# Tile offsets in rows of four words, and the fourth quad's z moved between the weighted sums, in a two-layer GATv2 kernel

### Which function is being tuned?

```python
xl = (x @ wl + bl).reshape(N, H, C)          # N, D, H, C = 12500, 128, 4, 32
xr = (x @ wr + br).reshape(N, H, C)
e = leaky_relu(xl[src] + xr[dst], 0.2)
alpha = einsum('ehc,hc->eh', e, att)
amax = segment_max(alpha, dst, num_segments=N)
ex = exp(alpha - amax[dst])
denom = segment_sum(ex, dst, num_segments=N)
a = ex / (denom[dst] + 1e-16)
out = segment_sum(xl[src] * a[:, :, None], dst, num_segments=N).reshape(N, H * C) + bias
```

### Which lines change?

The rows of tile offsets in SBUF now start at a multiple of four words: the buffer is moved to such an address, each of its two halves takes 20 words (`ROOM`) in place of 17 (`SLOT`), and PE's offsets are stored without the leading zero, so that PE reads words 0 to 15 of a row in place of 1 to 16 and DVE words 0 to 16 of its own. `upto` shares the columns of `running` to make room. On PE the old group's weighted sums begin without the fourth quad's `sum_z`, which now comes after the fourth of eight `weigh` calls, and its `score` after the seventh in place of the fourth. ACT copies the second half of the selection matrices before it splits the fourth quad. DVE scans the scores after fold 13 in place of 9, and makes `last` after fold 14 in place of 11 (folds counted from 0).

```diff
+ROOM = 20
@@ class Area
+    def align(self):
+
+        self.at = -(-self.at // 4) * 4
@@ prepare
-            link(nc.vector.tensor_scalar(trow[0:1, 1:STEPS + 1], tiles_b[0:1, :], float(3 * D), None, ALU.mult))
+            link(nc.vector.tensor_scalar(trow[0:1, 0:STEPS], tiles_b[0:1, :], float(3 * D), None, ALU.mult))
@@ edges
-        offs = [area.take(2 * SLOT, I32) for _ in range(RING)]
+        area.align()
+        offs = [area.take(2 * ROOM, I32) for _ in range(RING)]
...
-        upto = area.take(H * SLOT)
+        upto = running[:, 0:H * SLOT]
@@ load, on SyncE
-                sp.dma_start(offs[b][0:1, :].rearrange("p (w s) -> p w s", w=2),
+                sp.dma_start(offs[b][0:1, :].rearrange("p (w s) -> p w s", w=2)[:, :, 0:SLOT],
@@ load_tiles, on PE
-                    offs[b][0:1, 1:SLOT], engines=(PE,), min_val=0,
+                    offs[b][0:1, 0:G], engines=(PE,), min_val=0,
@@ body, on PE
                 if new:
-                    sum_z(g, r, b, 3, tiles)
                     score(g, 2)
                     turn_sel(g, b, 1)
                 for p in range(G // 2):
                     if old:
                         weigh(h, c, p)
                     if new and p == 3:
+                        sum_z(g, r, b, 3, tiles)
+                    if new and p == 6:
                         score(g, 3)
@@ body, on ACT
                 if new:
+                    keep_sel(g, b, 1)
                     part_z(g, 3)
-                    keep_sel(g, b, 1)
@@ body, on DVE
-                        offs[c][0:1, SLOT:2 * SLOT], engines=(DVE,), min_val=0, max_val=(TILES - 1) * W,
+                        offs[c][0:1, ROOM:ROOM + SLOT], engines=(DVE,), min_val=0, max_val=(TILES - 1) * W,
...
-                    if new and s == 9:
+                    if new and s == 13:
...
-                    if new and s == 11:
+                    if new and s == 14:
```

### Where does the old version spend its time?

How to read it: one execution, slowest core, us unless ns; L and a number is a source line. 1 busy time by engine, 2 the same in 40 slices (tenths; PEclk the granted TensorE clock), 3 DMA queues, 4 the chain that set the end, 5 groups by cost and what they waited for, 6 DMA issues and landing times. The chain is left out here.

```text
span 5577.4 us, 151061 instructions
## 1 busy us (share of the span) xinstructions
PE 4073.2 (73%) x46396; PEld 3276.5 (59%) x46396; DVE 3275.9 (59%) x10737; ACT 1720.7 (31%) x3302; POOL 3503.9 (63%) x3462
## 2 busy tenths in 40 slices
PE   3677777777777777777867777777777777777777
PEld 2465566666655666665655666666666655566555
DVE  6555555555555555555755555555555555555578
ACT  1333333333333333332323333333333333333233
POOL 1676666666676676661447676666666666676421
PEclk9888888888888888888988888888888888888889
DMA  3322222222222222220012222222222222222211
GB/s 111 90 74 71 72 72 71 72 75 71 71 72 72 72 72 71 75 68 15 23 42 78 72 72 72 72 72 73 74 71 72 72 72 72 72 72 72 51 46 53
DMA packets 218192, 382.13 MB, mean 69 GB/s; under 512 B 64798, under 2 KB 133803, under 8 KB 217963
## 3 DMA queue, kind: packets, MB, share of 16 engines
q0 software_dynamic: 108912, 226.44, 16.2%
q1 hardware_dynamic: 109052, 153.49, 8.4%
HBM read 359.12 MB, written 20.57 MB: 68 GB/s over the span
## 5 line engine op out<-in xcount | busy, mean ns | idle before, releaser
L516 POOL DMA_INDIRECT work<-xl_table,work x3328 | 3294.7, 990 | 1418.8 <-issue 971.1
L550 PE MATMUL e_z<-ident,work 128*128 128x128 f32 x3328 | 1177.2, 354 | 936.5 <-issue 883.9
L552 PE MATMUL e_z<-work,xr 128*128 128x128 bf16 x9984 | 1405.1, 264 | 0.0
L552 PEld LDWEIGHTS e_z<-work,xr 128*128 x9984 | 1129.1, 123 | 158.3 <-issue 0.2
L577 PE MATMUL e_o<-work 128*128 128x132 f32 x6656 | 1079.7, 296 | 184.0 <-DVE sums L783 108.7
L550 PEld LDWEIGHTS e_z<-ident,work 128*128 128x128 f32 x3328 | 599.9, 180 | 1026.5 <-issue 944.1
L783 DVE TENSOR_TENSOR sums<-sums,e_o 128x132 f32 x3328 | 963.3, 289 | 388.2 <-PE e_o L577 95.6
L652 ACT ACTIVATE work<-e_z 128x512 f32<-128x512 f32 x832 | 497.3, 598 | 2110.7 <-PE e_z L552 2070.6
L577 PEld LDWEIGHTS e_o<-work 128*128 128x128 f32 x6656 | 844.4, 190 | 393.7 <-DVE sums L783 376.9
L727 DVE TENSOR_REDUCE work<-e_small 128x80 f32<-128x240 f32 x208 | 84.9, 408 | 1336.3 <-PE e_small L602 738.5
L564 PE MATMUL e_scores<-work,att 128*32 128x128 f32 x13312 | 564.3, 289 | 0.1
(11 more groups left out here) (122 smaller groups left out, 3500.8 us busy)
## 6 DMA issues: line engine op xcount, KB each, us to landing
work<-node_rows SPq DMA_DIRECT2D x208, 512.0 KB, 3.9
work<-xl_table,work POOLq DMA_INDIRECT x3328
work<-flag_rows SPq DMA_DIRECT2D x832, 16.0 KB
work<-in_xT SPq DMA_DIRECT2D x14, 448.0 KB, 3.8
xl_table<-work POOLq DMA_DIRECT2D x14, 448.0 KB, 3.5
xl_table<-work SPq DMA_DIRECT2D x14, 448.0 KB, 3.0
work<-in_x SPq DMA_DIRECT2D x14, 448.0 KB, 4.1
out<-work SPq DMA_DIRECT2D x14, 448.0 KB, 3.0
```

Of the source, the lines that this page charges most:

```text
L516: nc.gpsimd.indirect_dma_start(out=xg[b][:, s, 0:D], out_offset=None, in_=xl_table, in_offset=bass.IndirectOffsetOnAxis(ap=idx[b][:, s:s + ...
L550: nc.tensor.matmul(zs, xg[b][:, s, 0:D], ident[:, :], is_transpose=True, start=True, stop=False)
L552: last_i = nc.tensor.matmul(zs, m["xr3"][:, bass.ds(tiles[s] + i * D, D)], selT[b][:, s, :], start=False, stop=(i == 2))
```

### How fast was the old version?

| quantity | value |
|---|---|
| time, median of 3 runs | 5573.6 us (5571.23 to 5574.54) |
| the profiled execution: time, span | 5579.1 us, 5577.4 us |
| granted TensorE clock, mean | 0.858 of full speed |
| PE busy | 4073.2 us, 73% |
| GpSimd (POOL) busy | 3503.9 us, 63% |
| DVE busy | 3275.9 us, 59% |
| ACT busy | 1720.7 us, 31% |

### Did it help?

Change in run time: -5.5%.

| kernel | time, median | range | runs |
|---|---|---|---|
| before | 5573.9 us | 5571.2 to 5574.5 | 4 |
| after | 5268.4 us | 5267.0 to 5271.2 | 4 |

The ratio is 0.9453, 95% interval 0.9437 to 0.947: 305.5 us less, 1.47 us for each of the 208 group iterations. Lines 516, 550, 552, 577, 584, 723, 727, 783, 800 and 808 of before are 522, 556, 558, 583, 590, 730, 734, 790, 807 and 815 of after.

The account below looks back on a forecast made before the run. The prediction took the group chain as the bound: 23.1 + 1.1 - 3.4 = 20.8 us, with GpSimd's gathers (20.5 us) then taking over. At 20.9 us a group, 458 us off gave 5130 us, range 5060 to 5750.

Parts of the forecast that it names:

- The aligned rows decide: PE's offset read before z: aligned rows cut 3.4 us a group, outweighing 1.1 us for later `last`; chain 20.8 us.
- Four words in one read, 4 x 0.29 = 1.2 us in place of 4.63, so 3.4 us less: PE's gap after the transpose: 16 aligned words cost 1.2 us in place of 4.63, so 3.4 us less a group.
- DVE's read of 17 words shrinks alike: DVE's 6.69 us gap before its reduction (L727), taken as reading 17 words, shrinks as PE's does.
- Three folds ahead of `last` cost 1.1 us a group: DVE's `last` after fold 14 in place of 11: three folds at 0.37 us each lengthen the chain by 1.1 us.
- GpSimd becomes the bound, 20.9 us a group: GpSimd's gathers allow no less than 20.5 us a group, the chain falls to 20.8; 20.9 us counted on.
- The total: Whole kernel: 208 group iterations each 2.2 us shorter, 458 us off, rounded to 5130 us with some new gather waits.
- The start of the sum: Group iteration before the change: 600/26 = 23.1 us, from 26 scans of L800 in 600 us.
- The way to the other side: Offset reads stay word by word, gap stays, folds ahead of `last` cost 190 us: about 5760 us; slower given 0.31.

### Why was the prediction right, and where its sum was off?

The change made the kernel 5.5% faster, 5573.9 to 5268.4 us. The cause is the layout of the tile offsets: with the aligned rows alone the kernel took 5125.7 us, 445 us less than before. The new places of DVE's scan and of `last` gave about a third of that back: with the aligned rows and these two places alone it took 5266.4 us, 141 us more. The new order on PE and ACT costs and gains nothing that shows: with it and the aligned rows, but DVE's old places, the kernel took 5115.2 us.

- *The aligned rows decide.* Right. PE loads 16 offsets into registers, by one load instruction a group in every kernel here, before it can start z. That load took 3.80 us (median of 208) with the rows of before, which start one or three words past a multiple of four words of the buffer, and 3.81 us with rows moved to two words past one (that kernel took 5790.0 us); it took 1.11 us with rows at a multiple of four. The buffer itself began at a multiple of four words before the change too, so `align` moves nothing; the halves of 20 words and the dropped zero do it.
- *Four words in one read, 4 x 0.29 = 1.2 us in place of 4.63, so 3.4 us less.* Here the sum was off most: it took PE's whole gap between the transpose of `last` and z for the read. The read alone is 3.80 us, 0.24 us a word, and about 0.5 us of the gap is other instructions of PE that are not counted as busy, which stayed; the mean gap went from 4.30 to 1.60 us, so 2.70 us less. The 4.63 us are also the longest of a cycle of three groups. The prediction said that the trace does not show the read; it does, under the line of the load. That four words come in one read fits the 1.11 us, and DVE's aligned load of 17 words, 0.24 us longer than PE's of 16, fits it as well. At the slow starts, however, 17 words on DVE took only 0.02 us longer than 16 on PE, which a read of one word after another at one price would not give; how the words are fetched stays open.
- The Trainium skill, "Runtime: NRT & Kernel Launch", section "Instruction fetch mechanics", gives about 200 ns a register, in bulk too; by the page's section "Terms" these are loads from HBM. The rows here lie in SBUF, and no run here times a load from HBM, so none can test it; for SBUF this case has 3.80/16 = 0.24 us a register at the slow starts and 1.11/16 = 0.07 us at the quick one.
- *DVE's read of 17 words shrinks alike.* Right, from 3.83 to 1.34 us, but of little weight, since DVE waits for PE's picks of the maxima after it. With DVE's row alone one word off the read took 3.83 us again and the kernel 5295.9 us, 27 us more. The prediction took DVE's 6.69 us of idle time for that read; the last 3 us of them were the wait for the picks.
- *Three folds ahead of `last` cost 1.1 us a group.* Right in kind, a little small: from the first message product to `last` it is 8.86 us after and 7.49 us before, means of six groups, so 1.37 us more. On the old rows the new order cost 217 us, 1.04 us a group. On the aligned rows the late places cost 141 us, 0.68 us a group, because without them the gathers and not the chain set the end.
- *GpSimd becomes the bound, 20.9 us a group.* This step failed. With 0.7 us less from the gap and 0.3 us more for the folds than forecast, the chain stayed over the gathers: 21.3 us a group, and GpSimd still waits 23.4 us in 600 for the weighted sums. With the aligned rows alone it waits 1.2 us, and there the forecast bound is real: 20.6 us a group.
- *The total.* From 1400 to 2000 us a group took 22.76 us before and 21.30 us after: 2.69 us less from the transpose to z, 0.18 less from z to DVE's first reduction, 0.03 more from there to the message products and 1.38 more from these to `last`. That is 1.46 us less, and 1.47 by the times. Forecast were 2.2 us, hence 5130 us against 5268. The start of the sum, 23.1 us a group from 26 scans in 600 us, was itself 0.3 us too long, so that its errors partly cancelled.
- *The clock.* The mean granted TensorE clock of the profiled runs rose from 0.858 to 0.885, but it explains at most a small part of the 1.46 us. The stretch from z to DVE's first reduction, which PE fills with z and the scores, became only 0.18 us shorter, 4.79 to 4.61 us, and with the new order on the old rows it took 4.62 us at a mean granted clock of 0.861.
- *The way to the other side.* Words read one by one at any address would have given about 5760 us. The kernel that has just that, the new order on the old rows, took 5788.1 us. The range, 5060 to 5750 us, reached from the gathers' pace almost to this figure, so that the time fell inside it says little; what was borne out is the direction and its cause.

### What carries over to other kernels?

When an engine stands at "issue" ahead of work with run-time addresses, look up its register loads in the trace by their line, and look at where they read: from a row that starts at a multiple of four words the load took 1.11 us here in place of 3.80, for a change of layout alone. Once such a gap is gone, another engine is close behind as the bound, so a reordering that was meant to fill the old gap has to be timed apart from it. An operation that releases the next iteration, such as `last` here, belongs as early in its engine's queue as its inputs allow: three folds put ahead of it lengthened the chain by 1.4 us a group.

### What did the runs show of the hardware?

- One load of 16 registers from a row in SBUF took PE 3.80 us (median) when the row started one, two or three words past a multiple of four words of the buffer, and 1.11 us when it started at one. DVE's load of 17 registers took 3.83 us at such starts and 1.34 us at a multiple of four.
- An indirect gather of 128 rows took 0.98 to 0.99 us of GpSimd, and the next followed after 0.3 us where it had nothing else to wait for; 16 of them are 20.6 us, the floor of a group that the kernels with aligned rows and an early `last` reach. The page of the kernel with the aligned rows alone has PE at 80%:

```profile
span 5118.8 us, 151061 instructions
...
PE 4085.2 (80%) x46396; PEld 3248.3 (63%) x46396; DVE 3281.0 (64%) x10737; ACT 1720.2 (34%) x3302; POOL 3479.5 (68%) x3462
```

So a PE that is busy 80% of the span is not the limit there; GpSimd, busy 68% with its gaps for issue left out, is.
